# Ternary weight setup: pieces loaded as bf16 by GpSimd's casting DMA, sizes and signs made bitwise on VectorE, and part of the setup placed inside the first feed-forward

### Which function is being tuned?

```python
def ternary_quant(w_fp32, g=64):
    w = w_fp32.astype(jnp.bfloat16)
    w_g = w.reshape(-1, g)
    scale = jnp.clip(jnp.mean(jnp.abs(w_g), axis=-1, keepdims=True), 1e-08, None)
    q = jnp.clip(jnp.round(w_g / scale), -1, 1)
    w_hat = (q * scale).reshape(w.shape)
    return w + jax.lax.stop_gradient(w_hat - w)
...
x = L0_attn_u                                   # (2, 1024, 256)
xn = _layernorm(x, axis=-1)
x = x + _L0_attn_ref(xn, ...) + _L0_ffn_ref(xn, w_gate_up, w_proj)   # state-space scan with a 4-tap convolution; gated feed-forward
xn = _layernorm(x, axis=-1)
x = x + _L1_attn_ref(xn, ...) + _L1_ffn_ref(xn, ...)                 # causal attention; ternary feed-forward
```

### Which lines change?

The three pieces are requested by GpSimd as DMAs that cast f32 to bf16 on their way, ahead of its constants. VectorE makes the size with a bitwise AND of the bf16 word with 0x7FFF (the undoubled absolute value; the guard on the mean becomes 0.5e-8) and a sign of +2 or -2 from AND 0x8000, OR 0x4000. ScalarE's sizes, signs and cast and VectorE's two casts are gone. The low part of the turned tokens goes from GpSimd to VectorE. The loads of the small weights are requested behind the load of the second chunk's decays. The fifth convolution tile, the third piece's quantisation, the bias products on TensorE and the output bias go into steps 0 to 4 of the first feed-forward, and the next span's normalisation goes from steps 1 to 4 to steps 4 to 7.

```diff
--- before.py
+++ after.py
@@ -338,9 +339,8 @@
 
         return mem.bitcast(BF16)
 
-    stage = [g.arena_c[:, 0:2048], g.arena_c[:, 2048:4096], g.arena_a[:, 3090:5138]]
     wb = [half_words(g.arena_d[:, 1024 * i:1024 * (i + 1)]) for i in range(3)]
-    size = [half_words(g.xs_mem[:, 1024 * i:1024 * (i + 1)]) for i in range(3)]
+    size = [half_words(m) for m in (g.xs_mem[:, 0:1024], g.xs_mem[:, 1024:2048], g.arena_a[:, 3602:4626])]
     signed = [half_words(m) for m in (g.zs_mem[:, 0:1024], g.zs_mem[:, 1024:2048], g.arena_d[:, 3072:4096])]
     scale = [half_words(m) for m in (g.arena_b[:, 6144:7168], g.arena_b[:, 7168:8192], g.arena_a[:, 5138:6162])]
     quantised_to = [g.wguT[:, 0, :], g.wguT[:, 1, :], g.wpT[:, :, :].rearrange("p j d -> p (j d)")]
@@ -349,14 +349,14 @@
     fgt, flt = (g.yacc[:, D * i:D * (i + 1)].bitcast(BF16).rearrange("p (t d) -> p t d", d=D) for i in range(2))
     bf2 = g.yacc[:, 0:D]
     unseen2 = g.hacc[:, 0:QB]
-    bv_cols = g.hsil[:, 1, 0:PAIRS * P].rearrange("p (k q) -> p k q", k=PAIRS)
+    bv_cols = g.arena_a[:, 3090:3090 + PAIRS * P].rearrange("p (k q) -> p k q", k=PAIRS)
     fsum, fhalf, fneg = (g.fstat[:, i:i + 1] for i in range(3))
     alog, aexp = g.astat[:, 0:1], g.astat[:, 1:2]
 
     ld_gu, ld_win, ld_conv, ld_small, ld_ffn = (
         [sem(f"ld_gu{i}") for i in range(pieces)], sem("ld_win"), sem("ld_conv"), sem("ld_small"), sem("ld_ffn"))
-    size_ready, sign_ready, wb_ready, sums_ready, scale_ready = (
-        sem("size_ready"), sem("sign_ready"), [sem(f"wb_ready{i}") for i in range(pieces)], sem("sums_ready"), sem("scale_ready"))
+    size_ready, sign_ready, sums_ready, scale_ready = (
+        sem("size_ready"), sem("sign_ready"), sem("sums_ready"), sem("scale_ready"))
     guarded, kept, sized, joined, diff_ready, quantised = (
         sem("guarded"), sem("kept"), sem("sized"), sem("joined"), sem("diff_ready"), [sem(f"quantised{i}") for i in range(pieces)])
     fsum_ready, fsum_full, f_ready = sem("fsum_ready"), sem("fsum_full"), sem("f_ready")
@@ -371,17 +371,16 @@
 
     def load(sp, x_loaded):
 
-        gu = g.w_gate_up.rearrange("(k p) h -> k p h", p=P)
         xin = g.u.rearrange("(t p) d -> p t d", p=P)
         sp.dma_start(g.x[:, 0:TT, :], xin[:, 0:TT, :]).then_inc(x_loaded[0], 16)
-        sp.dma_start(stage[0], gu[0]).then_inc(ld_gu[0], 16)
         sp.dma_start(g.cw[:, :, :].rearrange("p i w -> p (i w)"), g.conv_w).then_inc(ld_taps, 16)
         sp.dma_start(g.x[:, TT:2 * TT, :], xin[:, TT:2 * TT, :]).then_inc(x_loaded[1], 16)
-        sp.dma_start(stage[1], gu[1]).then_inc(ld_gu[1], 16)
         sp.dma_start(g.win[:, :, :], g.W_in.rearrange("(k p) n -> p k n", p=P)).then_inc(ld_win, 16)
         for dst, src in ((g.cb[:, :], g.conv_b), (g.dtb[:, :], g.dt_bias), (alog, g.A_log)):
             sp.dma_start(dst, src).then_inc(ld_conv, 16)
-        sp.dma_start(stage[2].rearrange("p (j d) -> p j d", d=D), g.w_proj.rearrange("(j p) d -> p j d", p=P)).then_inc(ld_gu[2], 16)
+
+    def load_later(sp):
+
         sp.dma_start(st_f, g.w_ffn.rearrange("(k p) o -> p k o", p=P)).then_inc(ld_ffn, 16)
         for dst, src in (
             (g.wo0[:, :, :], g.W_out0.rearrange("(i p) n -> p i n", p=P)),
@@ -401,6 +400,13 @@
         ):
             sp.dma_start(dst, src).then_inc(ld_small, 16)
 
+    def load_as_bf16(pool):
+
+        gu = g.w_gate_up.rearrange("(k p) h -> k p h", p=P)
+        pool.dma_start(wb[0], gu[0]).then_inc(ld_gu[0], 16)
+        pool.dma_start(wb[1], gu[1]).then_inc(ld_gu[1], 16)
+        pool.dma_start(wb[2].rearrange("p (j d) -> p j d", d=D), g.w_proj.rearrange("(j p) d -> p j d", p=P)).then_inc(ld_gu[2], 16)
+
     def small_loaded(engine):
 
         engine.wait_ge(ld_small, 16 * small_loads)
@@ -438,16 +444,6 @@
 
         engine.wait_ge(made, made_count)
 
-    def to_bf16(act, p):
-
-        act.wait_ge(ld_gu[p], 16)
-        nc.scalar.copy(wb[p], stage[p]).then_inc(wb_ready[p], 1)
-
-    def to_bf16_early(dve, p):
-
-        dve.wait_ge(ld_gu[p], 16)
-        nc.vector.tensor_copy(wb[p], stage[p]).then_inc(wb_ready[p], 1)
-
     def first_root(pool):
 
         pool.wait_ge(first_var, 1)
@@ -468,14 +464,16 @@
         nc.gpsimd.tensor_copy(g.mask2[:, :], unseen2).then_inc(bo_joined, 1)
         nc.gpsimd.tensor_tensor(g.bo[:, :], g.bo[:, :], bf2, ALU.add).then_inc(bo_joined, 1)
 
-    def sizes(act, p):
-
-        act.wait_ge(ld_gu[p], 16)
-        nc.scalar.activation(size[p], stage[p], ACT.Abs, scale=2.0).then_inc(size_ready, 1)
-
-    def signs(act, p):
-
-        nc.scalar.activation(signed[p], stage[p], ACT.Sign).then_inc(sign_ready, 1)
+    def sizes(dve, p):
+
+        dve.wait_ge(ld_gu[p], 16)
+        nc.vector.tensor_scalar(size[p].bitcast(U16), wb[p].bitcast(U16), 0x7FFF, None, ALU.bitwise_and).then_inc(size_ready, 1)
+
+    def signs(dve, p):
+
+        dve.wait_ge(ld_gu[p], 16)
+        nc.vector.tensor_scalar(signed[p].bitcast(U16), wb[p].bitcast(U16), 0x8000, 0x4000, ALU.bitwise_and,
+                                ALU.bitwise_or).then_inc(sign_ready, 1)
 
     def means(act, p):
 
@@ -523,20 +521,33 @@
     def keep(dve, p):
 
         dve.wait_ge(scale_ready, 4 * (p + 1))
-        nc.vector.tensor_scalar(scale[p], scale[p], 1e-8, None, ALU.max).then_inc(guarded, 1)
+        dve.wait_ge(size_ready, p + 1)
+        nc.vector.tensor_scalar(scale[p], scale[p], 0.5e-8, None, ALU.max).then_inc(guarded, 1)
         dve.wait_ge(guarded, p + 1)
         nc.vector.tensor_tensor(size[p], size[p], scale[p], ALU.is_gt).then_inc(kept, 1)
 
-    def straight_through(engine, ops, p):
-
-        engine.wait_ge(kept, p + 1)
-        engine.wait_ge(sized, p + 1)
-        ops.tensor_tensor(signed[p], size[p], signed[p], ALU.mult).then_inc(joined, 1)
-        engine.wait_ge(joined, p + 1)
-        engine.wait_ge(wb_ready[p], 1)
-        ops.tensor_tensor(signed[p], signed[p], wb[p], ALU.subtract).then_inc(diff_ready, 1)
-        engine.wait_ge(diff_ready, p + 1)
-        ops.tensor_tensor(quantised_to[p], wb[p], signed[p], ALU.add).then_inc(quantised[p], 1)
+    def ternary(dve, p):
+
+        dve.wait_ge(kept, p + 1)
+        dve.wait_ge(sized, p + 1)
+        nc.vector.tensor_tensor(signed[p], size[p], signed[p], ALU.mult).then_inc(joined, 1)
+
+    def step_from_weight(dve, p):
+
+        dve.wait_ge(joined, p + 1)
+        dve.wait_ge(ld_gu[p], 16)
+        nc.vector.tensor_tensor(signed[p], signed[p], wb[p], ALU.subtract).then_inc(diff_ready, 1)
+
+    def weight_and_step(dve, p):
+
+        dve.wait_ge(diff_ready, p + 1)
+        nc.vector.tensor_tensor(quantised_to[p], wb[p], signed[p], ALU.add).then_inc(quantised[p], 1)
+
+    def straight_through(dve, p):
+
+        ternary(dve, p)
+        step_from_weight(dve, p)
+        weight_and_step(dve, p)
 
     def first_norm_stats(dve, x_loaded):
 
@@ -741,6 +752,8 @@
                         sp.wait_ge(over_chunk, c - 1)
                     sp.dma_start(g.bca[c % 2].rearrange("p h t -> p (h t)"), g.acum_d[c, :].partition_broadcast(P)).then_inc(
                         bca_loaded[c % 2], 16)
+                    if c == 1:
+                        setup.load_later(sp)
             part_ready = (q1_ready, q2_ready, q3_ready)
 
             def stack_q(s):
@@ -816,18 +829,11 @@
 
                 inverse_root(norm_no + 1, slice(TT * s, TT * s + TT), g.veps, g.rstd, ln_var, ln_rstd)
 
-            def low_turned(s):
-
-                for k in range(KD):
-                    evacuated(pool, ("turn", s, k))
-                    nc.gpsimd.tensor_tensor(g.xlo[:, k, :], g.xnT[:, k, :], g.xhi[:, k, :], ALU.subtract).then_inc(xlo_ready, 1)
-
+            setup.load_as_bf16(pool)
             setup.constants(pool)
             setup.first_root(pool)
             setup.tap_matrices(pool)
             norm_root(0, 1)
-            pool.wait_ge(setup.quantised[0], 1)
-            low_turned(0)
             setup.value_bias(pool)
             setup.small_products(pool)
             for s in range(SPANS):
@@ -1042,28 +1048,22 @@
                         take[kind](span, i)
 
 
-            setup.sizes(act, 0)
-            setup.signs(act, 0)
             setup.means(act, 0)
             for k in range(KD):
                 take_turned(0, k)
-            setup.sizes(act, 1)
-            setup.signs(act, 1)
             setup.means(act, 1)
             setup.decay_rates(act)
             take_dt(0)
             take_conv(0, 0)
             take_conv(0, 1)
-            setup.sizes(act, 2)
             take_conv(0, 2)
-            setup.signs(act, 2)
             take_conv(0, 3)
             setup.means(act, 2)
             take_conv(0, 4)
             take_conv(0, 5)
-            setup.to_bf16(act, 2)
-            setup.small_loaded(act)
             for s in range(SPANS):
+                if s:
+                    setup.small_loaded(act)
                 decay_exponents(TT * s, range(NH))
                 if s == 0:
                     take_tap_sum(0)
@@ -1432,27 +1432,27 @@
 
```

(42 more changed lines are left out.)

### Where does the old version spend its time?

One profiled execution on the slowest core, in us unless ns is written; L12 is line 12 of the kernel. 1 busy time (PEld: TensorE's weight loads), 2 busy tenths in 40 slices (PEclk: granted clock), 3 DMA queues, 4 the chain that ended last, 5 costly groups with the idle time before them and its releaser, 6 DMA issues. The chain is left out here.

```text
span 255.8 us, 4779 instructions; the slowest of 8 cores (252.4 to 255.8 us)
## 1 busy us (share of the span) xinstructions
PE 210.4 (82%) x1651; PEld 131.4 (51%) x1651; DVE 208.7 (82%) x451; ACT 168.1 (66%) x320; POOL 50.5 (20%) x64
## 2 busy tenths in 40 slices
PE   0056979988879987898979689979999889799893
PEld 0033334434445565784434377768875556455562
DVE  0589999998999999799558999998766978789812
ACT  2199999999699993091698798820044555445661
POOL 3311366002210033122103201045411400000000
PEclk9997999999999999799999799999997999999999
DMA  6999823200002022001000010059501893000000
GB/s 132 297 316 253 241 61 113 82 3 0 0 0 85 3 86 82 1 13 72 0 0 1 4 82 13 21 108 120 62 0 43 127 117 33 3 24 0 3 3 24
DMA packets 12821, 16.80 MB, mean 66 GB/s; under 512 B 2742, under 2 KB 10742, under 8 KB 12534
## 3 DMA queue, kind: packets, MB, share of 16 engines
q1 hardware_dynamic: 12796, 16.48, 27.9%
HBM read 12.25 MB, written 0.29 MB: 49 GB/s over the span
## 5 line engine op out<-in xcount | busy, mean ns | idle before, releaser
L1703 PE MATMUL mm<-xnT,win 128*128 128x512 f32 x80 | 36.5, 601 | 0.7 <-DVE x L1270 0.7
L1725 PE MATMUL mm<-xparts,wguT 128*128 128x512 f16 x128 | 28.6, 379 | 1.6 <-DVE h L1541 1.2
L1703 PEld LDWEIGHTS mm<-xnT,win 128*128 128x128 f32 x80 | 14.8, 192 | 17.5 <-issue 15.5
L1725 PEld LDWEIGHTS mm<-xparts,wguT 128*128 128x128 bf16 x128 | 12.3, 98 | 17.2 <-DVE h L1541 2.3
L898 ACT ACTIVATE arena_b<-arena_b,dtok 128x128 f32<-128x128 f32 x64 | 21.0, 410 | 0.0
L1340 DVE CUSTOM_DVE_ANT_0 hacc<-mm,mask 128x512 bf16<-128x512 f32 x25 | 16.6, 680 | 1.4 <-PE mm L1789 1.4
L2011 PE MATMUL bank_s<-xs_mem,arena_c 128*32 128x128 f32 (+3 forms) x384 | 15.8, 255 | 1.5 <-ACT h L1009 0.7
L811 POOL TENSOR_TENSOR arena_d<-arena_d 128x256 f32<-128x256 f32 x7 | 5.5, 792 | 55.1 <-ACT arena_d L1144 55.1
L500 PE MATMUL bank_t<-xs_mem,pairs 128*128 128x512 bf16 x3 | 1.6, 527 | 18.0 <-ACT xs_mem L474 18.0
L801 POOL TENSOR_TENSOR hacc<-hacc,hsq 128x512 f32<-128x512 f32 x6 | 7.8, 1293 | 42.7 <-ACT hsq L1111 29.3
L1227 DVE SCALAR_TENSOR_TENSOR arena_a<-arena_a,cw 128x512 f32<-128x512 f32 x21 | 15.7, 754 | 0.5
(11 more groups left out here) (254 smaller groups left out, 554.6 us busy)
## 6 DMA issues: line engine op xcount, KB each, us to landing
arena_b<-acum_d SPq DMA_DIRECT2D x8, 512.0 KB, 3.6
arena_c<-in_w_gate_up SPq DMA_DIRECT2D x2, 1024.0 KB, 12.2
arena_a<-arena_a SPq DMA_DIRECT2D x12, 128.0 KB, 5.7
arena_b<-arena_a SPq DMA_DIRECT2D x12, 128.0 KB, 6.7
win<-in_W_in SPq DMA_DIRECT2D x1, 1312.0 KB, 16.0
x<-in_u SPq DMA_DIRECT2D x2, 512.0 KB, 9.7
arena_a<-in_w_proj SPq DMA_DIRECT2D x1, 1024.0 KB, 18.6
wqkvT<-in_W_qkv SPq DMA_DIRECT2D x1, 768.0 KB, 9.6
```

Source lines behind the costliest of these rows:

```text
L1703: last = nc.tensor.matmul(bank_of(tile)[0:cols, :], g.win[:, k, c0:c0 + cols], g.xnT[:, k, :], start=(k == 0), stop=(k == KD - 1))
L1725: last = nc.tensor.matmul(bank_of(tile), g.wguT[:, k, col:col + P], part[:, k, :], start=(k == 0 and part is g.xhi), stop=(k == KD - 1 and ...
```

### How fast was the old version?

| what | before |
|---|---|
| median of 3 runs | 271.42 us (257.44 to 271.85) |
| the profiled execution's own time | 257.64 us |
| its span, slowest core | 255.8 us |
| busy PE, VectorE, ScalarE, GpSimd | 210.4, 208.7, 168.1, 50.5 us |
| VectorE busy in 40 to 50, 60 to 70, 90 to 100 us | 9.86, 10.00, 9.70 of 10 us |
| ScalarE: six sizes and signs, one cast (L474, L478, L444) | 1.9 to 2.0 us each |
| low part of turned tokens, two subtractions: on VectorE (L1202), on GpSimd (L823) | 1.29 us, 3.63 us |
| first operation of VectorE (behind the load of x) | at 8.29 us |

### What happened to the run time?

Run time went up by 8.2%.

The changed kernel took 279.43 us (median of 4 runs, 277.02 to 281.73) beside 265.15 us of the kernel before, a ratio of 1.0824 (95% interval 1.0534 to 1.1114). The profiled execution took 280.98 us, with a span of 279.0 us on its slowest core; the page before stands at 257.64 and 255.8 us. That ratio holds more than the change, since TensorE had a granted clock of 0.956 to 0.980 on the cores of the profiled execution before and 0.842 to 0.882 on those after; seven runs of the changed kernel beside ten of the kernel before on one chip gave 1.0383 (1.0308 to 1.0458), and that is the size of the change in these runs.

What follows compares the result with a forecast made beforehand. VectorE was taken to bound the stretch from 13 to about 74 us. Its work nearly even (0 to 1 us more), the first feed-forward ending 2 to 3 us later, passed on, took 257.6 us to 260 us, range 254.5 to 267.

Steps and rivals of the forecast that it cites:

- VectorE's own work is nearly even: VectorE, 13 to about 74 us: casts off, bitwise operations and low parts on, less GpSimd contention; sum 0 to 1 us more.
- VectorE idles 2 to 3 us before the first gate and owes 9.4 us after it: Before the first feed-forward: VectorE ready at about 46 us, gate at 48 to 49; the 9.4 us moved behind it follow.
- The start costs nothing: Before the first gate: the scan that cumulates the step sizes, at 31.2 us before, would run at about 31 us.
- The small weights, requested late, are only a risk: Loads behind the first decay loads: only if VectorE or TensorE waits 6 us more, about 267 us; slower by over 2%: 0.29.
- ScalarE's lost 13 us bring little: ScalarE loses 13 us of work but gains little, since its chain before the first gate needs the cumulated steps.
- The end of the feed-forward moves by 2 to 3 us, and later stages pass this on: First feed-forward, ending at about 74 us before: it would end 2 to 3 us later, and later stages would keep that delay.
- The number of the time: Whole kernel: 260 us from 257.6 us profiled, undisturbed executions meant; chances 0.15 faster by over 2%, 0.56 within, 0.29 slower.

### Why was the prediction wrong?

The forecast was 260 us, 2.4 us more than the 257.6 us of the profiled execution, with 267 us as the upper end. The main cause of what was measured is a wait made where there had been none: 9.4 us of work on the third piece, a convolution tile and the bias, which had kept VectorE busy until after the first gate was ready, was put behind that gate into a feed-forward that VectorE already fills (the gate is ScalarE's activation of the first step, which VectorE needs for its first product). With this placement alone on the old kernel VectorE idled 6.44 us ahead of the gate on core 0, and the first feed-forward grew from 19.6 to 28.9 us and ended 6.1 us later than on core 0 before; on cores at full clock the kernel took 6.0 us more. The other edits cost the remaining 4.45 us: with the convolution tile, the third piece and the normalisation put back, the changed kernel spans 258.25 us against 253.8 us before. The two add up to 10.45 us, and the whole change measures 9.9 us (263.7 against 253.8 us); in both of these kernels the bias stands inside the feed-forward, so they don't divide the change quite cleanly.

- **VectorE's own work is nearly even.** Right. The bitwise operations took 0.69 us each as forecast, and the maximum that GpSimd had drawn out to 1.65 us fell back to 0.69 us. The Trainium skill, in "SBUF — State Buffer", section "SBUF: two separate sides", says that VectorE and GpSimd share one pair of ports as an exclusive lock, and that where both need it, one waits for the other's whole instruction. The trace agrees in part: the same maximum took 0.69 us with GpSimd idle and 1.65 us beside a subtraction of GpSimd; but the 0.96 us more are less than that subtraction's 1.8 us (3.63 us for two), so a wait for the whole of it is not seen. Part of the contention only moved: inside the feed-forward, beside GpSimd's products of the late small weights, the convolution tile took 3.17 instead of 2.32 us and the third piece's maximum 1.21 instead of 0.69 us. The busy time from VectorE's start to the end of the feed-forward did not change.
- **VectorE idles 2 to 3 us before the first gate and owes 9.4 us after it.** The mechanism was right, its size was not, and this is the larger of the two terms that failed: the placement alone idled VectorE for 6.44 us and cost 6.0 us. In the changed kernel the idle time was 4.95 us, since the first gate came at 51.71 us, not at 48 to 49, and VectorE had reached it at 47.5 us. I had the gate come earlier because ScalarE had less to do; ScalarE instead waited 1.02 us for the load of the cumulated steps and 1.32 us for a product of TensorE, which was busy without a gap from 25 to 45 us. On the cores whose clock had already fallen to 0.81 the idle time was 6.48 us instead of 4.95, which also points to TensorE as what sets the gate.
- **The start costs nothing.** This step failed outright. I took the step sizes to be cumulated at about 31 us and did not price the casting loads' effect on x. The scan ran at 31.9 to 34.1 us on the eight cores (median 33.1), before at 28.9 to 31.2 us (29.5). My forecast was read from core 5, where x came last (VectorE's first operation at 8.29 us, on the others at 4.31 to 6.98) and which therefore shows no wait for the second half of x; six of the other seven waited 1.0 to 3.2 us for it and one 0.4 us. In the changed kernel VectorE started at 4.40 us on the profiled core, but waited 2.02 us for the first piece and 4.71 us for the second half of x (4.7 to 6.0 us on the eight cores), which shares the DMA engines with three casting loads. Those write half the bytes of an f32 load but took 11.5 us (median of two) and 19.8 us to land, where the f32 loads had taken 12.2 and 18.6 us. Requesting two of them only behind x brought the scan to a median of 31.2 us and 1.3 to 1.85 us of span; that is what an experiment shows of this term. Of the 4.45 us the scan's delay accounts for 3.0 us (32.5 against 29.5 us with the placement undone); how the rest divides among the loads, the bitwise operations and GpSimd's products is open.
- **The small weights, requested late, are only a risk.** On the profiled core of the changed kernel VectorE did not wait for them, but with the placement undone the feed-forward took 22.3 us with them late and 20.1 us with them early. The gain does not show in the span (258.25 and 258.1 us): with the small weights early, GpSimd's products of them ran at 32 to 39 us beside VectorE, whose operations there were stretched, and the feed-forward started 0.9 us later.
- **ScalarE's lost 13 us bring little.** Right: putting that time back as idle copies changed the span by 0.1 us at full clock.
- **The end of the feed-forward moves by 2 to 3 us, and later stages pass this on.** It moved by 8.1 us between the two profiled cores (82.26 against 74.21 us): 12.0 us more idle time of VectorE less 3.9 us of earlier start. By the median of the cores it moved by 10.0 us at nearly full clock (82.7 against 72.7 us), and the span by 9.9 us, so that it was passed on is right.
- **The number of the time.** The forecast was made from a profile with a granted clock of 0.956 to 0.980, and the profiled execution after had 0.842 to 0.882. The same change of clock makes 9.7 us in the kernel before (263.5 against 253.8 us). This belongs to no part of the change, since the kernel before had it in 68 of 80 core executions when both ran side by side, and the changed one in 36 of 56. The slowest core of the profiled execution (0.842) was another 5 us above the median of its kind (279.0 against 273.95 us). It stood at 0.52 from 240 to 250 us, where the kernel before was at full clock; how much of the 5 us that makes was not measured. At like clock the forecast was 2.4 us and the measurement 9.9 to 10.45 us, so the clock does not account for the miss.

What the lower clock hangs on is open. That dense projections or TensorE's waits in the feed-forward bring it was not borne out: it came and stayed away in every kernel, often from one run to the next.

### What carries over to other kernels?

Before work is moved out of a stretch, ask what that stretch waits for: as far as the engine has to wait there for another engine's chain anyway, the work in it was free, and moving it behind the wait costs the idle time that opens (here 6 of 9.4 us). Read the cores beside the slowest one too: a late load on that core can hide a wait that all the others have. A load that writes half the bytes is not a load that lands in half the time, and asked for first on a second queue it pushes back whatever shares the DMA engines with it. Compare spans of cores with like granted clock before naming a cause, and run old and new side by side.

### What did the runs show of the hardware?

- **Pairs of cores at a clock between the two levels.** Neighbouring cores (0 and 1, 2 and 3, 4 and 5, 6 and 7) mostly went together to a granted clock of 0.81 and stayed there for long stretches, while the other pair of the same die often kept nearly its full clock. In one execution of the changed kernel cores 0, 1, 6 and 7 had a mean of 0.867 to 0.881 and cores 2 to 5 of 0.942 to 0.968. In the profiled execution cores 2, 4 and 6 were at 0.81 from about 33 us, core 1 from about 90 us, and they left it between 190 and 240 us. It cost about 10 us in both kernels. The Trainium skill, in "TensorE: Matmul & The Clock Gate", Part 1, tells of a peak-current limit that takes a whole die to 13/16 (81.2%) of the full clock. The level agrees with the 0.81 of the windows; that a whole die goes is not what these runs show, since in the first of these executions two cores of each die were near full clock.
- **Casting loads.** In the first 20 us the changed kernel's DMA engines were busy for 0.96 of the time and moved 188 GB/s; before it was 0.86 and 252 GB/s. Bytes are counted as they are written (1.57 MB for the three casting loads), so part of this is the halving itself. But over the first 60 us these 1.57 MB took 20.5% of the 16 engines' time, and the 6.40 MB of the other queue 42.3% (13.1% against 6.6% per MB). Per byte written the casting loads took twice as long, about what the other queue took per byte if the f32 values that they read are counted. Together that is 62.8% of the engines' time, in the kernel before 54.4%.
- **Half clock after a thin stretch.** In the changed kernel TensorE was busy for 1.04 of 3 us from 70 to 73 us, its clock then fell to 0.50 for about 10 us and was back at its upper level at 84 us. With the next span's normalisation made early, a core of mean clock 0.955 stayed at 1.00 from 70 to 85 us, where one of the changed kernel at 0.954 had fallen to 0.50; yet this gave nothing on cores at full clock (264.35 against 263.7 us).
